# Turning attention probabilities by DVE and DRAM instead of PE, with weighing two slots later, in a two-layer perceiver kernel

## The edit

PE no longer turns the probabilities (but for the last two batches of each layer). DVE turns them in 32x32 blocks (`flip`, two instructions of 128x512 per batch), SyncE stores the 512 KB of a batch to DRAM, and four loads of 128 KB bring the blocks back with the partitions regrouped, into `probT`. The weighing of a batch comes two slots later than before, and its merge too; the values and reciprocals are kept in four buffers each. Both halves of the values share one bank (`bank[4]`) and are copied out by one ACT instruction of 128x512 instead of two of 128x256; in the second layer the same is done with keys (`bank[6]`) and turned keys (`bank[7]`). The context loads after the first two move from SyncE's queue to ACT's.

```diff
+        vb += [sb(f"vb{i}", [P, KW2, D]) for i in (2, 3)]
+        halves = [sb(f"turned_probs{i}", [P, 4, KW2, 4, T]) for i in range(2)]
...
+        WEIGH_AHEAD, MERGE_AHEAD, LATE = -2, -3, 2
+        bounce = [nc.dram_tensor(f"bounce{i}", [P, 4 * KW2 * 4 * T], F32, kind="Internal").ap() for i in range(2)]
...
+            def regroup(l, n, k, j, it):
+                q = xs[l]
+                n1, _, j1, _ = ahead(n, k, j, it, -1)
+                if there(n1) and not late(n1, j1):
+                    p = j1 % 2
+                    sp.wait_ge(stored[p], 16 * (pairs(l, n1, j1) + 1))
+                    after(sp, q["pvw"], batch(n1, j1) - 1)
+                    for a in range(4):
+                        sp.dma_start(probT[p][T * a:T * a + T].rearrange("k g w i q -> k g (w i q)"),
+                                     bounce[p].rearrange("(g k) (a x) -> a k g x", k=T, a=4)[a]).then_inc(regrouped[p], 16)
+                if late(n, j):
+                    return
+                p = j % 2
+                sp.wait_ge(q["flip"], 2 * batch(n, j) + 2)
+                after(sp, regrouped[p], 64 * pairs(l, n, j))
+                sp.dma_start(bounce[p], halves[p].rearrange("p a w i q -> p (a w i q)")).then_inc(stored[p], 16)
...
@@ tensor
                 def weigh(n, k, j, it):
-                    pe.wait_ge(q["turnc"], KW2 * b + 2)
+                    n1, k1, j1, pair = ahead(n, k, j, it, WEIGH_AHEAD)
...
+                        pe.wait_ge(regrouped[j1 % 2], 64 * (pairs(l, n1, j1) + 1))
+                        of = probT[j1 % 2]
...
                 def slot(n, k, j, it):
                     scores(n, k, j, it)
-                    turns(n, k, j, it, 0)
-                    keys(n, k, j, it, 0)
-                    keys(n, k, j, it, 1)
-                    if there(n):
-                        project(n, k, j)
-                    turns(n, k, j, it, 1)
-                    values(n, k, j, it, 0)
-                    values(n, k, j, it, 1)
-                    weigh(n, k, j, it)
+                    project(n, k, j)
+                    turn_late(n, k, j)
+                    if l == 1:
+                        turn_queries(n, j)
+                        turn_keys(n, k, j, it)
+                    keys(n, k, j, it)
+                    weigh(n, k, j, it)
+                    values(n, k, j, it)
...
@@ scalar
-                    A(probT[j % 2][:, 0, :, :].rearrange("p i q -> p (i q)"), bank[4][:, :], copy).then_inc(q["turnc"], 1)
-                    A(vb[j2 % 2][:, w, :], bank[6 + w][:, 0:D], copy).then_inc(q["vc"], 1)
+                    A(vb[j2].rearrange("p w d -> p (w d)"), bank[4][:, :], copy).then_inc(q["vc"], 1)
...
@@ vector
-                    V.tensor_copy(probT[j % 2][:, 1, :, :].rearrange("p i q -> p (i q)"), bank[4][:, :]).then_inc(q["turnc"], 1)
+                def flip(n, k, j, it, w):
+                    dve.wait_ge(q["probs"], 4 * b + 4)
+                    after(dve, stored[j % 2], 16 * pairs(l, n, j))
+                    V.transpose(halves[j % 2][:, :, w, :, :].rearrange("p a i q -> p i a q"),
+                                prob[j % 2][:, :, w * P:w * P + P].rearrange("p i (a r) -> p i a r", r=T)).then_inc(q["flip"], 1)
...
                 def slot(n, k, j, it):
+                    merge(n, k, j, it)
...
                     maxima(n, k, j, it, 0)
                     maxima(n, k, j, it, 1)
+                    if l == 0:
+                        flip(n, k, j, it, 0)
+                    flip(n, k, j, it, 1)
+                    turned_late(n, k, j)
                     shares(n, k, j, it)
-                    turned(n, k, j, it)
```

More of the change, by code:

```diff
@@ L268, in perceiver_block @@
         assert ar.at < 21024
-        probT = [ar.take(KW2, 4, P) for _ in range(2)]
+        probT = [ar.take(4, KW2, 4, T) for _ in range(2)]
         parts_of = ar.take(P)
@@ L281, in perceiver_block @@
         rowsum = [xsmall[:, 8 + 4 * i:12 + 4 * i] for i in range(2)]
-        rcp = [xsmall[:, 16 + 4 * i:20 + 4 * i] for i in range(2)]
+        rcp = [xsmall[:, 32 + 4 * i:36 + 4 * i] for i in range(QB)]
         rowmax = [xsmall[:, 24 + 4 * i:28 + 4 * i] for i in range(2)]
@@ L297, in perceiver_block @@
         EARLY = 3
+        WEIGH_AHEAD, MERGE_AHEAD, LATE = -2, -3, 2
+        stored = [sem(f"bounce_stored{p}") for p in range(2)]
+        regrouped = [sem(f"regrouped{p}") for p in range(2)]
+        bounce = [nc.dram_tensor(f"bounce{i}", [P, 4 * KW2 * 4 * T], F32, kind="Internal").ap() for i in range(2)]
         OUT_SLOT = 3
@@ L310, in there, with late, pairs, keyed @@
             return not isinstance(n, int) or 0 <= n < NT
+        def late(n, j):
+            return isinstance(n, int) and n == NT - 1 and j >= QB - LATE
+        def pairs(l, n, j):
+            return (QB * NT - LATE) // 2 * l + QB // 2 * n + j // 2
+        def keyed(v):
+            return v.rearrange("p (a w r) -> p w a r", a=4, w=KW2)
         def batch(n, j):
@@ L406, in perceiver_block, with biases, after, slots @@
         block = ctx.enter_context(nc.Block())
+        def biases(t):
+            return bank[(1, 2, 0, 3)[t // 2]][:, D * (t % 2):D * (t % 2) + D]
+        def after(eng, sem, value):
+            if not isinstance(value, int) or value > 0:
+                eng.wait_ge(sem, value)
+        def slots(eng, slot, first, last=None, alone=2):
+            for s in range(first, 0 if last is None else last):
+                slot(s // QB, s // QB % 2, s % QB, None)
+            if last is not None:
+                return
+            for k in range(2):
+                for j in range(QB):
+                    slot(k, k, j, None)
+            with eng.Fori(1, (NT - alone) // 2) as it:
+                for k in range(2):
+                    for j in range(QB):
+                        slot(2 * it + k, k, j, it)
+            for k in range(alone):
+                for j in range(QB):
+                    slot(NT - alone + k, k % 2, j, None)
+        def quads(eng, body):
+            for k in range(2):
+                body(k, k, True)
+            with eng.Fori(1, NT // 2 - 1) as it:
+                for k in range(2):
+                    body(2 * it + k, k, True)
+            for k in range(2):
+                body(NT - 2 + k, k, k == 0)
+        def tiles(eng, body):
+            for k in range(EB):
+                body(k, k, 0, 2)
+            with eng.Fori(1, ROUNDS - 1) as it:
+                for k in range(EB):
+                    body(EB * it + k, k, it, 2)
+            for k in range(LAST):
+                body(NTILE - LAST + k, k, ROUNDS - 1, min(2, LAST - 1 - k))
         @block.sync
@@ L441, in cross_loads @@
                     expert_results(0)
[L442 to L447, removed]
+                    sp.wait_ge(xs[l]["kw"], QB * KW2)
+                    sp.wait_ge(xs[l]["dc"], QB)
+                    load_ctx(l, 0, 2)
+                slots(sp, lambda n, k, j, it: regroup(l, n, k, j, it), 0, NT * QB)
+            def regroup(l, n, k, j, it):
[9 more added lines that the diff above has]
+                if late(n, j):
+                    return
+                p = j % 2
+                sp.wait_ge(q["flip"], 2 * batch(n, j) + 2)
+                after(sp, regrouped[p], 64 * pairs(l, n, j))
+                sp.dma_start(bounce[p], halves[p].rearrange("p a w i q -> p (a w i q)")).then_inc(stored[p], 16)
             def expert_traffic(l):
@@ L515, in _ @@
             sp.wait_ge(out_stored, 16 * PIECES)
[L517 to L562, removed]
         @block.tensor
@@ L603, in turn_last_keys, with keys @@
                     ins.then_inc(q["lastkeys"], 1)
[L606 to L620, removed]
+                def keys(n, k, j, it):
                     n2, k2, j2, pair = ahead(n, k, j, it, KEYS_AHEAD[l])
@@ L624, in keys, with turn_keys @@
                         return
[L625 to L628, removed]
+                    b2 = batch(n2, j2)
+                    pe.wait_ge(q[f"ctx{k2}"], 16 * (pair + 1))
+                    for w in range(KW2):
                         if l == 0:
[L630 to L636, removed]
+                            after(pe, q["kc"], KW2 * (b2 - 1) + w + 1)
+                        elif w == 0:
+                            after(pe, q["kc"], b2)
+                        for c in range(KC):
+                            if l == 0:
+                                o, a, v = bank[6 + w][:, 0:S], wkv[l][:, c, w * P:w * P + P], ctxb[k2][:, c, j2 * S:j2 * S + S]
+                            else:
+                                o, a, v = bank[6][:, w * D:w * D + D], ctxb[k2][:, c, j2 * S + w * P:j2 * S + w * P + P], wkv[l][:, c, 0:D]
+                            ins = mm(o, a, v, start=(c == 0), stop=(c == KC - 1))
+                        ins.then_inc(q["kw"], 1)
+                def turn_keys(n, k, j, it):
                     n2, k2, j2, pair = ahead(n, k, j, it, TURN_AHEAD)
@@ L640, in turn_keys, with turn_queries, values @@
                         return
```

(150 more changed lines are left out.)

151 lines of the change are left out of this document (50 added, 101 removed).

## The program it belongs to

```python
q = split_heads(query @ Wq + bq)
k = split_heads(key @ Wk + bk)
v = split_heads(value @ Wv + bv)
scores = einsum('bhqd,bhkd->bhqk', q, k) / sqrt(HS) + mask * -1e9
attn = softmax(scores)
out = einsum('bhqk,bhkd->bhqd', attn, v)
x = x + out.reshape(...) @ Wo + bo
```

## Baseline

| what | value |
|---|---|
| time, median of 3 runs | 1049.71 us (1045.27 to 1049.87) |
| span of the profiled execution | 1044.2 us |
| PE busy | 907.7 us (87%) |
| PE weight loads busy | 752.9 us (72%) |
| DVE busy | 563.7 us (54%) |
| ACT busy | 464.8 us (45%) |
| POOL busy | 339.2 us (32%) |
| share of the chain that ended last | PE 67%, DVE 15%, POOL 5% |
| of it, L698 (transposes of probabilities) | 5% |
| of it, L662 and L633 (values, keys) | 8% each |
| L698 matmuls in all | 512, 79.7 us busy |

### One profiled run, no edit

One profiled execution on the slowest core, in us unless ns is written; L12 is line 12 of the kernel. 1 busy time (PEld: TensorE's weight loads), 2 busy tenths in 40 slices (PEclk: granted clock), 3 DMA queues, 4 the chain that ended last, 5 costly groups with the idle time before them and its releaser, 6 DMA issues.

```text
span 1044.2 us, 24853 instructions
## 1 busy us (share of the span) xinstructions
PE 907.7 (87%) x8814; PEld 752.9 (72%) x8814; DVE 563.7 (54%) x1772; ACT 464.8 (45%) x1377; POOL 339.2 (32%) x388
## 2 busy tenths in 40 slices
PE   4999999978895799999986788999988665999993
PEld 3677777755584799999964566777765545999992
DVE  3666666542384711111178597778884575633334
ACT  2777767743343123233324566767766552010110
POOL 1411112000210611111143587877782441511111
PEclk9999999998998899999988799999999795999997
DMA  8211117200000789888460110011000000899984
GB/s 243 90 43 43 43 40 209 76 2 1 1 1 1 307 334 371 323 330 323 171 212 0 41 43 20 24 43 41 0 1 2 1 2 22 315 375 337 335 305 136
DMA packets 55781, 135.86 MB, mean 130 GB/s; under 512 B 16712, under 2 KB 36432, under 8 KB 46864
## 3 DMA queue, kind: packets, MB, share of 16 engines
q1 hardware_dynamic: 51952, 124.48, 33.8%
q0 software_dynamic: 3744, 10.26, 2.5%
HBM read 117.34 MB, written 17.38 MB: 129 GB/s over the span
## 4 chain that ended last, share of the span: by engine, by line
PE 67%; DVE 15%; POOL 5%; issue 4%; DMA 3%; ACT 3%; SPq 3%; DVEq 0%; POOLq 0%; ACTq 0%
PE lower L1067 14%; PE upper L1077 11%; PE upper L662 8%; PE upper L633 8%; PE upper L698 5%; PE lower L684 3%; PE upper L715 3%; PE upper L841 2%; PE upper L735 2%; POOL xslot L2147 1%; PE upper L1040 1%; PE upper L644 1%; DVE x L1977 1%; POOL arena L2017 1%; SPq L429 1%
## 5 line engine op out<-in xcount | busy, mean ns | idle before, releaser
L1067 PEld LDWEIGHTS lower<-arena 128*128 128x128 f32 x1472 | 171.3, 192 | 5.4 <-DVE arena L1914 3.2
L1067 PE MATMUL lower<-arena 128*128 128x128 f32 x1472 | 172.1, 275 | 2.5 <-DVE arena L1914 1.7
L1077 PE MATMUL upper<-arena 128*128 128x256 f32 x552 | 126.4, 379 | 0.0
L2153 POOL DMA_INDIRECT ytok<-arena,dest x46 | 44.1, 959 | 243.4 <-DVE arena L1928 221.8
L662 PE MATMUL upper<-wkv,arena 128*128 128x256 f32 x512 | 121.4, 379 | 0.0
L1077 PEld LDWEIGHTS upper<-arena 128*128 128x128 f32 x552 | 101.5, 190 | 12.0
L1423 ACT ACTIVATE arena<-lower,arena 128x128 f32<-128x128 f32 x184 | 52.5, 368 | 127.2 <-PE lower L1067 127.2
L662 PEld LDWEIGHTS upper<-wkv,arena 128*128 128x128 f32 x512 | 94.0, 190 | 11.2
L698 PE MATMUL upper<-const,arena 128*128 128x128 f32 x512 | 79.7, 279 | 6.8 <-ACT arena L1229 6.2
L698 PEld LDWEIGHTS upper<-const,arena 128*128 128x128 f32 x512 | 59.2, 142 | 28.4 <-issue 12.4
L633 PE MATMUL upper<-wkv,arena 128*128 128x256 f32 x256 | 71.7, 414 | 5.2 <-ACT arena L1166 4.9
(11 more groups left out here) (249 smaller groups left out, 1737.7 us busy)
## 6 DMA issues: line engine op xcount, KB each, us to landing
arena<-in_ew_dram SPq DMA_DIRECT2D x69, 1024.0 KB, 7.5
arena<-in_ctxT_dram SPq DMA_DIRECT2D x16, 1028.0 KB, 5.1
arena<-in_ew_dram SPq DMA_DIRECT2D x23, 512.0 KB, 8.2
xslot<-zero SPq DMA_DIRECT2D x2, 2967.0 KB, 18.6
arena<-xslot SPq DMA_DIRECT2D x46, 129.0 KB, 4.8
xn<-ytok SPq DMA_DIRECT2D x8, 256.0 KB, 4.2
outT<-ytok SPq DMA_DIRECT2D x8, 256.0 KB, 4.9
x<-in_x_dram SPq DMA_DIRECT2D x1, 1024.0 KB, 5.7
```

The costliest lines, as they stand in the source:

```text
L1067: ins = mm(bank[1 + half][:, i * P:i * P + P], ew[k][:, at:at + P], exT[k % 2][:, c, :], start=(c == 0), stop=(c == KC - 1))
L1077: ins = mm(bank[4 + k % 2][:, 0:D], eh[k % 2][:, i, :], ew[k][:, at:at + D], start=(i == 0), stop=(i == nh - 1))
L2153: G.indirect_dma_start(out=ytok[l], out_offset=bass.IndirectOffsetOnAxis(ap=dest[k][:, 0:1], axis=0), in_=eys[k], in_offset=None).then_inc ...
```

## On the chip

The kernel now needs 1.2% more time.

The changed kernel took 1061.73 us (median of 6 runs, 1054.04 to 1067.0), the kernel before 1049.79 us in the same comparison: a ratio of 1.0119, 95% interval 1.0079 to 1.0158. It is slower by 1.2%.

A forecast was written before the change was run, and what follows sets the result against it. The DRAM trip was to bound the first layer (15 us gained); the second layer's slot was taken as 6.3 us (19 us gained); draining cost 4 us. So 1049.7 - 30 = 1020 us, range 996 to 1052 us.

The forecast's parts named there:

- PE sets the pace of the first layer, and 1.03 us of transposes in its slot can go.: First cross-attention: PE alone paces the 5.91 us slot; removing 1.03 us of transposes would leave 4.9 us by PE alone.
- The trip lands in 9 us, and two slots hold it, from flips that end 4.3 us into a slot to a weighing 2.4 us into the next but one: 5.45 us a slot, 15 us gained.: First layer: store and four loads through DRAM land in 9 us, so the slot is 5.45 us, 15 us gained.
- The store, the loads and the context share the queues, and that may make the trip longer.: Slower case, both layers: a 15 us trip gives 1150 us, 11.5 us gives 1075; chance of over 0.5% slower 0.16.
- DVE holds the flips without trouble.: DVE's slot work loses a copy and gains two block transposes, from 3.6 to 4.2 us, which it can hold.
- The second layer's slot falls from 6.9 to 6.3 us; 19 us gained.: Second layer: PE would allow 5.9 us, POOL needs 5.6, DVE about 5.4; slot taken as 6.3, gaining 19 us.
- Draining two more slots of weighing costs 4 us.: End of each layer: draining two more slots of weighing gives back some 4 us of the gain.

## Afterwards

### Why the prediction was wrong

The prediction was 1020 us; measured were 1061.73. Main cause of the slower kernel: in the first cross-attention the trip of the turned probabilities through DRAM (a 512 KB store and four 128 KB loads for each of 30 batches) costs 24.3 us and eats the whole gain. With the store and the loads left out, and the weighing reading the flipped blocks where they lay, the kernel took 1029.13 us, a ratio of 0.9839 (0.9779 to 0.9898) to the kernel before, and that layer, from its first to its last exponential, 166.2 us instead of 190.5 (187.5 before the change). The forecast missed as much again in the second cross-attention, where 19 us less were forecast and 2.9 more measured.

- *PE sets the pace of the first layer, and 1.03 us of transposes in its slot can go.* Right as to the cause, too large in size. Without the trip the slot is PE alone again and takes 5.27 us against 5.91: 0.64 us less, not 1.03. Keys and values stand at 1.93 us each in the chain where they stood at 1.74, which is the rest; why they do was not tried.
- *The trip lands in 9 us, and two slots hold it, from flips that end 4.3 us into a slot to a weighing 2.4 us into the next but one: 5.45 us a slot, 15 us gained.* This is the step that failed, in its overlap and not in the trip's length. From the store's issue to the landing of the last load the trip took 9.2 us on average (7.8 to 12.2), and the flips did end 4.3 us into a slot. But the sum has no term for a store that is ready and waits. SyncE issues in the order of its program: a store, then, when it has landed, its four loads, then the next store. So from the end of the flips to the issue of their store it was 2.1 us on average, put at nothing. With it the same sum gives, by my estimate, (9.2 + 2.1 + 4.3 - 2.4) / 2 = 6.6 us; from store to store it was 6.3 us on average. The old slot took 5.91 us, and 6.17 on average with the output projection in every fourth (106.77 to 131.45 us for four). So the layer changed by +3.0 us instead of -15. That the 13 shortest of 29 took 5.2 to 5.6 us, near the forecast 5.45, is luck: they are one store's landing and four issues, not half a trip.
- *The store, the loads and the context share the queues, and that may make the trip longer.* This was the prediction's way to a slower end, at 11.5 to 15 us a trip, with a chance of 0.16. The sharing was there; the length was not, as two of the 30 trips took over 11.5 us. Beside each of the six 1028 KB context loads one round from store to store took 7.1 to 9.4 us; the other 23 took 5.9 us on average. With context loads of 128 KB in this layer it took 176.3 us, so 14.2 of the trip's 24.3 us come from running beside the large ones.
- *What of the rest is the transfers and what the order of the issues stays open.* One load in place of four (the regrouping left out) saved three issues of 0.43 us, and the next store then landed in 6.0 us instead of 3.7; the layer took 192.7 us. With the stores issued from ACT's queue it took 190.5 us, but there a ready store waited 1.9 us behind the copy of the values, so that run did not take the wait away. The Trainium skill, DMA: Bandwidth & Descriptors, section Issuing engines are not separate DMA queues, says that transfers started by different engines run on the same 16 DMA engines, and that another issuer saves only the time to issue; the traces agree in that the 512 KB store landed in 3.5 us from ACT's queue and in 3.7 from SyncE's.
- *DVE holds the flips without trouble.* Right in the first layer: with one 32x32 block turned per 32 partitions instead of sixteen it took 191.2 us against 190.5. Wrong in the second.
- *The second layer's slot falls from 6.9 to 6.3 us; 19 us gained.* Failed too. The layer grew from 213.8 to 216.7 us. DVE was put at 5.4 us of a 6.3 us slot by sums of busy time, and a share of busy time says nothing about the order of the work. In this layer DVE was busy 35.38 of 40 us, and every fourth slot it runs a series of twelve small instructions for the keys' norms ahead of the merge and the maxima that PE and ACT wait for. The series stood there before the change too, but took 3.9 to 4.9 us (from 656 us on) and now 5.9 to 7.5 (from 664 us on), as more of it now runs beside instructions of POOL. Between 640 and 760 us ACT's exponentials waited 32.9 us for DVE's maxima, 0.3 us before the change, and PE 9.1 us for the merge, in four waits, one behind each series. With flips cut to a sixteenth of their columns the layer still took 208.0 us, and with the trip left out as well 207.6, so leaving both out brought the layer 6.2 us below the kernel before and no more. That this series is what holds it is read from the trace and was not tried by a run of its own.
- *Draining two more slots of weighing costs 4 us.* Too small. From the first layer's last exponential to its last residual addition it was 12.5 us instead of 10.2, and at the second layer's end 16.8 instead of 11.3, so 7.8 us in all. Without the trip the stretch after the second layer was back at 242.3 us (242.0 before), so there the trip's latency stood open, with nothing to cover it. Between the layers 4 to 7 us were lost in the changed kernel and in all six variants of it, trip or not; 2.3 us are the drain, the rest was not isolated. The mean granted clock of the stretch behind the first drain was 0.72 (236 to 260 us) against 0.83 (230 to 254 us before), a mix of 2.4 and 1.2 GHz; in the drain ahead of it PE had waited for merges and was busy 9.46 of 16 us (226 to 242 us).

The second layer's series, in the timeline of the changed kernel (start us, us, engine, line, what; in brackets the idle time before and what ended it):

```profile
721.83 1.28 POOL L2062 TENSOR_TENSOR arena<-arena,ropew 128x512 f32<-128x512 f32 x1
...
722.09 1.10 DVE L1670 TENSOR_SCALAR root_v<-arena 128x128 f32<-128x128 f32 x1
...
723.18 1.27 POOL L2064 TENSOR_TENSOR arena<-arena 128x512 f32<-128x512 f32 x1
...
723.22 1.31 DVE L1671 TENSOR_SCALAR root_y<-root_v 128x128 int32<-128x128 int32 x1
...
724.57 1.09 DVE L1672 TENSOR_SCALAR root_y<-root_y 128x128 int32<-128x128 int32 x1
...
725.69 0.60 DVE L1674 SCALAR_TENSOR_TENSOR root_t<-root_v,root_y 128x128 f32<-128x128 f32 x1
...
726.98 0.29 DVE L1674 SCALAR_TENSOR_TENSOR root_t<-root_v,root_y 128x128 f32<-128x128 f32 x1
...
729.03 0.29 DVE L1594 TENSOR_TENSOR arena<-upper,arena 128x128 f32<-128x128 f32 x1
...
729.57 0.65 PE L764 MATMUL upper<-arena,vb 128*32 128x64 f32 x32 [2.19 <-DVE arena L1594]
...
731.15 0.48 ACT L1268 ACTIVATE arena<-lower,arena 128x257 f32<-128x257 f32 x1 [4.86 <-DVE arena L1554]
```

From 722.09 to 728.9 DVE does nothing else; the merge (L1594) comes at 729.03, PE had then waited 2.19 us for it, and ACT 4.86 us for the maxima that follow. In the kernel before, the first and the last of the same twelve:

```profile
656.67 0.23 DVE L1613 TENSOR_SCALAR root_v<-arena 128x128 f32<-128x128 f32 x1
...
660.37 0.29 DVE L1619 SCALAR_TENSOR_TENSOR arena<-root_t,root_y 128x128 f32<-128x128 f32 x1
```

That is 660.66 - 656.67 = 3.99 us; from 657.37 us on POOL stood idle beside them.

### What to carry to other kernels

Before work leaves an engine for a trip through DRAM, price the trip as a round: add store, loads and their wait for the queue, also in the slots where other large transfers run, and compare the average round, not the quiet one, with the slot that is to be reached. A right length of the trip is not enough: write down in which order the queue issues its parts, and what a part that is ready waits for. Weighing later hides a trip only up to the room between the slots, and at the end of the stage the whole trip stands open. On an engine that takes its work in the order of the program look for the longest series that stands ahead of what others wait for; its share of busy time can't show it.

### What the runs showed of the hardware that was not expected

- Transfers of different queues slow each other: a 1028 KB context load landed in 7.4 us beside the trip and in 5.0 us without it, and stores of 512 KB beside it in up to 7.6 us instead of 3.6.
- A store of 512 KB issued 0.1 us behind a 512 KB load of the same queue landed in 6.0 us; behind four loads of 128 KB, issued over 1.8 us, in 3.7. So the data still ahead of it, more than the number of issues, seems to set when it lands.
- DVE's small instructions stretch beside POOL's: a tensor-scalar of 128x128 took 1.10 and 1.31 us while POOL ran 128x512 instructions of 1.28 and 1.27 us, ending just after each, and a scalar-tensor-tensor of the same shape that took 0.60 us there took 0.29 us when POOL stood idle. The Trainium skill, SBUF — State Buffer, section Who interferes with whom, says that DVE in its two-port modes, or with two SBUF inputs, and POOL share a pair of ports by an exclusive lock held for a whole instruction; the trace agrees, with DVE's 722.09 to 723.19 ending as POOL's 721.83 to 723.11 ends.
